# Graph attention with hidden layer norm: a unit of projections moved whole between two transposes, a second buffer of probabilities, and another order on VectorE and ScalarE

### Which function is being tuned?

```python
h = jnp.maximum(_layernorm(x, axis=-1), 0.0)
qkv = (h @ w_qkv).reshape(b, n, 3, H, hd).transpose(2, 0, 3, 1, 4)
q, k, v = (qkv[0], qkv[1], qkv[2])
attn = jnp.einsum('bhnd,bhmd->bhnm', q, k) * scale
attn = jnp.where(adj[None, None] == 0, -jnp.inf, attn)
attn = jax.nn.softmax(attn, axis=-1)
o = jnp.einsum('bhnm,bhmd->bhnd', attn, v).transpose(0, 2, 1, 3).reshape(b, n, d)
o = o @ w_proj + b_proj
x = x + o + _layernorm(o) * ln_gamma + ln_beta
```

### Which lines change?

TensorE runs a slot's unit whole, between the transposes of the two heads, where it ran half of it behind each. The probabilities get a second buffer, in a part of w_stage that is free after the weights are prepared, so an exponential waits for the transposes of two slots ago. VectorE takes the order: scale the heads, mask the first head, low part of the first transposed head, mask the second, evict this slot's own unit (before: the unit of the slot before, ahead of the masking), statistics, reciprocals (once for two slots, in the middle of the even slot), low part of the second transposed head. ScalarE copies the unit's high part between the two exponentials, and the second transposed head behind both. The input's transposes are one tile a slot in slots 20 to 27, in the unit's bank. The DMA queue takes stores and loads of a slot ahead of the row sums, and some stores, loads and units have other slots.

```diff
--- before.py
+++ after.py
@@ -46,14 +46,14 @@
 
 
 SLOT = (
-    (("qk", 0, 3), 0), (("proj", 2), -1), (("qk", 1, 0), 0), (("proj", 3), -1),
-    (("qk", 1, 1), 0), (("proj", 4), -1), (("qk", 1, 2), 0), (("proj", 5), -1),
+    (("proj", 2), -1), (("qk", 0, 3), 0), (("proj", 3), -1), (("qk", 1, 0), 0),
+    (("proj", 4), -1), (("qk", 1, 1), 0), (("proj", 5), -1), (("qk", 1, 2), 0),
     (("proj", 6), -1), (("qk", 1, 3), 0), (("proj", 7), -1), (("qk", 2, 0), 0),
     (("qk", 2, 1), 0), (("qk", 2, 2), 0), (("qk", 2, 3), 0), (("v", 1, 0), 0),
     (("v", 1, 1), 0), (("v", 1, 2), 0), (("v", 1, 3), 0), (("qk", 3, 0), 0),
-    (("qk", 3, 1), 0), (("qk", 3, 2), 0), (("qk", 3, 3), 0), (("qk", 0, 0), 1),
-    (("qk", 0, 1), 1), (("qk", 0, 2), 1), (("v", 0, 0), 1), (("v", 0, 1), 1),
-    (("v", 0, 2), 1), (("v", 0, 3), 1), (("proj", 0), 0), (("proj", 1), 0),
+    (("qk", 3, 1), 0), (("qk", 3, 2), 0), (("qk", 3, 3), 0), (("v", 0, 0), 1),
+    (("qk", 0, 0), 1), (("qk", 0, 1), 1), (("v", 0, 1), 1), (("v", 0, 2), 1),
+    (("qk", 0, 2), 1), (("v", 0, 3), 1), (("proj", 0), 0), (("proj", 1), 0),
 )
 assert len(SLOT) == SLOTS
 
@@ -62,12 +62,12 @@
     (("qk", 1, 1), 0), (("qk", 1, 2), 0), (("qk", 1, 3), 0), None, None, None,
 )
 
-HT_AT = {21: 0, 22: 2, 23: 4, 24: 6}
+HT_AT = {20 + t: t for t in range(TILES)}
 
 STATS_AT = {12 + t: t for t in range(TILES)}
 
-LOAD_AT = {28: (0, 0), 29: (1, 0), 30: (2, 0), 31: (3, 0), 3: (4, -1), 5: (5, -1), 6: (6, -1), 8: (7, -1)}
-STORE_AT = {1: 0, 2: 1, 4: 2, 6: 3, 8: 4, 10: 5, 11: 6, 13: 7}
+LOAD_AT = {22: (0, 0), 23: (1, 0), 24: (2, 0), 25: (3, 0), 2: (4, -1), 4: (5, -1), 5: (6, -1), 7: (7, -1)}
+STORE_AT = {1: 0, 2: 1, 3: 2, 5: 3, 7: 4, 9: 5, 11: 6, 13: 7}
 
 
 def unit_at(s, first, last):
@@ -124,7 +124,7 @@
         k_lo = sb("k_lo", [P, 2, N], F16)
 
         v = sb("v", [P, 2, 2, TILES, 2 * P], F16)
-        probs = sb("probs", [P, 2, N], F32)
+        probs_even = sb("probs_even", [P, 2, N], F32)
         pt = sb("pt", [P, 2, 2, 2, TILES, 2 * P], F16)
         ot_hi = sb("ot_hi", [P, PAIRS, N], F16)
         ot_lo = sb("ot_lo", [P, PAIRS, N], F16)
@@ -150,11 +150,13 @@
 
 
         x_next = w_stage[:].rearrange("p k n -> p (k n)")[:, 0:TILES * D].rearrange("p (t n) -> p t n", t=TILES)
+
+        probs = (probs_even[:], w_stage[:].rearrange("p k n -> p (k n)")[:, TILES * D:].rearrange("p (h n) -> p h n", h=2))
         wo_stage = v[:, 1].rearrange("p e t n -> p (e t n)").bitcast(F32).rearrange("p (k n) -> p k n", k=KT)
         w_abs = ot_lo[:].rearrange("p a n -> p (a n)").bitcast(I32)
 
         w_qkv_abs = [tile.rearrange(axes).bitcast(F32)[:, 0:3 * D] for tile, axes in (
-            (ot_hi[:], "p a n -> p (a n)"), (ot_lo[:], "p a n -> p (a n)"), (probs[:], "p h n -> p (h n)"),
+            (ot_hi[:], "p a n -> p (a n)"), (ot_lo[:], "p a n -> p (a n)"), (probs_even[:], "p h n -> p (h n)"),
             (v[:, 0], "p e t n -> p (e t n)"))]
         w_part = sb("w_part", [P, KT], F32)
         w_top = sb("w_top", [P, 2], F32)
@@ -303,7 +305,7 @@
 
             def turn_sums(n):
 
-                sp.wait_ge(inverted, 2 * n + 2)
+                sp.wait_ge(inverted, n + 1)
                 since(sp, inv_back, 32 * (n - 1))
                 with nc.allow_non_contiguous_dma("one element for each row"):
                     sp.dma_start(inv_rows[n % 2].rearrange("h (s p) -> p (h s)", p=P),
@@ -321,11 +323,6 @@
                 if first:
                     sp.wait_ge(w_ready, KT)
                 for s in range(SLOTS):
-                    n = (b * SLOTS + s) // 2
-                    if s % 2 == 0 and n >= 1:
-                        turn_sums(n - 1)
-                    if s % 2 and n >= 1:
-                        spread_sums(n - 1)
                     if s in STORE_AT and not first:
                         store(b - 1, STORE_AT[s])
                     if s in LOAD_AT:
@@ -337,6 +334,12 @@
                             sp.wait_ge(done["ht"], count(("ht", TILES - 1), b))
                         for half in range(2):
                             load_x_next(b if last else b + 1, half)
+                    n = (b * SLOTS + s) // 2 - 1
+                    if n >= 0:
+                        if s % 2 == 0:
+                            turn_sums(n)
+                        else:
+                            spread_sums(n)
 
             for t in range(RING):
                 sp.dma_start(xt[:, t, :], x_tiles[t]).then_inc(x_loaded[t], 16)
@@ -384,17 +387,15 @@
                                                     start=(i == 0), stop=(i == 2))
                 last.then_inc(scores_ready, 1)
 
-            def transposes(g, h, ht_last=None):
+            def transposes(g, h):
 
                 m = 2 * g + h
                 pe.wait_ge(exp_ready, m + 1)
                 for half in range(2):
                     since(pe, pt_ready, 2 * m - 1 + half)
-                    if ht_last is not None:
-                        pe.wait_ge(read["ht"], ht_last + half)
                     for i in range(4):
                         t = half * 4 + i
-                        last = nc.tensor.transpose(ps_t[:, half, i, :], probs[:, h, t * P:(t + 1) * P], ident[:])
+                        last = nc.tensor.transpose(ps_t[:, half, i, :], probs[g % 2][:, h, t * P:(t + 1) * P], ident[:])
                     last.then_inc(transposed, 1)
 
             def values(b, w, c, part):
@@ -474,27 +475,24 @@
                 for s in range(SLOTS):
                     g = b * SLOTS + s
                     behind = s > 0 or not first
-                    ht = None if last else HT_AT.get(s)
                     here = unit_at(s, first, last)
                     if first and s == SLOTS - 2:
                         pe.wait_ge(w_ready, KT + 1)
                     scores(b, s)
-                    ht_before = None if last else HT_AT.get(s - 1)
                     if behind:
-                        transposes(g - 1, 0, None if ht_before is None else (b + 1) * TILES + ht_before + 1)
+                        transposes(g - 1, 0)
                     if here:
-                        do(here[0], 0, 2, b + here[1], before, ps_f[:])
+                        do(here[0], 0, 1, b + here[1], before, ps_f[:])
                     if behind:
                         transposes(g - 1, 1)
-                    if here:
-                        do(here[0], 1, 2, b + here[1], None, ps_f[:])
-                    if ht is not None:
-                        for i in range(2):
-                            pe.wait_ge(pt_ready, 2 * (2 * (g - 1) + 1) + i + 1)
-                            h_transposes(b + 1, ht + i, x_next[:, ht + i, :], ps_t[:, i].rearrange("p a n -> p (a n)"))
+                    values_of(b, s, first)
                     if here:
                         before = (here[0], b + here[1])
-                    values_of(b, s, first)
+                    if s in HT_AT and not last:
+                        t = HT_AT[s]
+                        pe.wait_ge(read[before[0][0]], count(*before))
+                        h_transposes(b + 1, t, x_next[:, t, :], ps_f[:])
+                        before = (("ht", t), b + 1)
 
             pe.wait_ge(ident_ready, 1)
             for t in range(TILES):
@@ -521,11 +519,12 @@
 
         @block.vector
         def _(dve):
-            def invert_sums(g):
-
-                dve.wait_ge(exp_ready, 2 * g + 2)
-                since(dve, inv_out, 16 * (g // 2 - 1))
-                nc.vector.reciprocal(inv_sum[:, g // 2 % 2, :, g % 2], row_sum[:, g % RING, :]).then_inc(inverted, 1)
+            def invert_sums(n):
+
+                dve.wait_ge(exp_ready, 4 * n + 4)
+                since(dve, inv_out, 16 * (n - 1))
+                nc.vector.reciprocal(inv_sum[:, n % 2].rearrange("p h s -> p s h"),
+                                     row_sum[:, 2 * n % RING:2 * n % RING + 2, :]).then_inc(inverted, 1)
 
             def low_transposed(g, h, j, chunk):
                 c, col = j // 2 % 2, j % 2 * P
@@ -615,31 +614,29 @@
             def batch(b, first, last):
                 for s in range(SLOTS):
                     g = b * SLOTS + s
-                    prior = unit_before(s, first, last)
+                    here, prior = unit_at(s, first, last), unit_before(s, first, last)
                     behind = s > 0 or not first
                     j, chunk = (s - 1) % TILES, b * (SLOTS // 2) + (s - 1) // 2
-                    if behind:
-                        invert_sums(g - 1)
                     if s % 2 and g >= 5:
                         scale_heads((g - 5) // 2)
-                    if prior:
-                        take(prior[0], b + prior[1], ps_f[:])
-                    if prior and prior[0][0] == "proj":
-                        o_statistics(prior[0][1], count(prior[0], b + prior[1]))
-                    two_ago = unit_before(s - 1, first, last) if s else None if first else (SLOT[SLOTS - 2][0], -1)
-                    if two_ago and two_ago[0][0] == "proj":
```

(33 more changed lines are left out.)

### What did one profiled run look like?

One profiled execution on the slowest core, in us unless ns is written; L12 is line 12 of the kernel. 1 busy time (PEld: TensorE's weight loads), 2 busy tenths in 40 slices (PEclk: granted clock), 3 DMA queues, 4 the chain that ended last, 5 costly groups with the idle time before them and its releaser, 6 DMA issues.

```text
span 4165.8 us, 90535 instructions
## 1 busy us (share of the span) xinstructions
PE 3957.3 (95%) x34816; PEld 2534.4 (61%) x34816; DVE 3431.2 (82%) x6174; ACT 2777.7 (67%) x5002; POOL 1055.6 (25%) x1541
## 2 busy tenths in 40 slices
PE   5999999999999999999999999999999999999997
PEld 3665666656666566665656656566565666656564
DVE  6888888888888888888888888888888888888877
ACT  5776766657666676766767667676676766667664
POOL 3114123140321303213041230412314032130313
PEclk9999999999999999999999999999999999999999
DMA  4013031130311303012030211303113031120401
GB/s 132 10 19 57 13 56 24 19 60 10 58 22 23 57 10 60 20 26 54 12 63 16 49 30 17 61 12 57 24 19 59 10 58 22 26 54 10 62 17 29
DMA packets 232907, 149.77 MB, mean 36 GB/s; under 512 B 148129, under 2 KB 180897, under 8 KB 232481
## 3 DMA queue, kind: packets, MB, share of 16 engines
q1 hardware_dynamic: 232480, 143.99, 18.5%
HBM read 109.84 MB, written 34.08 MB: 35 GB/s over the span
## 4 chain that ended last, share of the span: by engine, by line
PE 74%; DVE 16%; issue 5%; another core or an unknown queue 2%; DMA 2%; ACT 1%; DVEq 0%; POOL 0%; SPq 0%; POOLq 0%
PE ps_f L429 24%; PE ps_t L397 20%; PE ps_o L411 16%; PE ps_s L383 12%; DVE ps_s L544 6%; DVE pt L535 3%; PE ps_t L469 2%; ACT probs L785 1%; DVE q_lo L577 1%; DVE x_st L610 1%; DVE o_t L569 1%; DVE o_st L590 1%; DMA inv_rows<-inv_sum 1%; DVE norm_t L599 1%
## 5 line engine op out<-in xcount | busy, mean ns | idle before, releaser
L772 ACT ACTIVATE pt<-ps_t 128x512 f16<-128x512 f32 x2048 | 1135.1, 596 | 943.3 <-PE ps_t L397 893.9
L544 DVE CUSTOM_DVE_ANT_0 ps_s<-ps_s,mask,score_scale 128x1024 f32<-128x1024 f32 x1024 | 1316.6, 1286 | 239.9 <-PE ps_s L383 233.5
L535 DVE SCALAR_TENSOR_TENSOR pt<-ps_t,pt 128x512 f16<-128x512 f32 x2048 | 1312.7, 682 | 2.0 <-ACT pt L772 1.9
L397 PE MATMUL ps_t<-ident,probs 128*128 128x128 f32 x8192 | 1157.0, 282 | 123.9 <-DVE pt L535 122.9
L397 PEld LDWEIGHTS ps_t<-ident,probs 128*128 128x128 f32 x8192 | 869.8, 141 | 577.8 <-issue 506.0
L785 ACT ACTIVATE probs<-ps_s,neg_max 128x1024 f32<-128x1024 f32 x1024 | 1142.4, 1116 | 84.1 <-DVE neg_max L544 81.2
L884 POOL TENSOR_TENSOR ot_lo<-o_f,ot_hi 128x256 f16<-128x256 f32 x256 | 171.5, 670 | 2366.3 <-ACT ot_hi L778 2259.9
L411 PE MATMUL ps_o<-pt,v 128*64 128x256 f16 x12288 | 768.3, 275 | 0.6 <-DVE o_f L551 0.6
L411 PEld LDWEIGHTS ps_o<-pt,v 128*64 128x64 f16 x12288 | 631.1, 110 | 172.0 <-issue 93.0
L383 PE MATMUL ps_s<-k_hi,q_lo 64*128 64x512 f16 x2048 | 393.9, 381 | 7.0 <-ACT probs L785 7.0
L429 PE MATMUL ps_f<-ht_lo,w_hi 128*128 128x512 f16 x1012 | 384.9, 380 | 10.1 <-DVE o_t L569 8.1
(11 more groups left out here) (108 smaller groups left out, 4045.1 us busy)
## 6 DMA issues: line engine op xcount, KB each, us to landing
xt<-in_x SPq DMA_DIRECT2D x128, 256.0 KB, 3.1
w_stage<-in_x SPq DMA_DIRECT2D x32, 1024.0 KB, 16.0
inv_b<-inv_rows SPq DMA_DIRECT2D x512, 64.0 KB, 3.5
out<-xt SPq DMA_DIRECT2D x120, 256.0 KB
pt<-in_adj SPq DMA_DIRECT2D x2, 2048.0 KB, 10.2
inv_rows<-inv_sum SPq DMA_DIRECT2D x256, 2.0 KB
w_stage<-in_L_gnn_w_qkv SPq DMA_DIRECT2D x4, 768.0 KB, 8.4
out<-w_stage SPq DMA_DIRECT2D x8, 256.0 KB
```

The costliest lines, as they stand in the source:

```text
L397: last = nc.tensor.transpose(ps_t[:, half, i, :], probs[:, h, t * P:(t + 1) * P], ident[:])
L535: nc.vector.scalar_tensor_tensor(out=pt[:, c, 1, h, tiles, col:col + P], in0=ps_t[:, half, :, :], scalar=P_SCALE, in1=pt[:, c, 0, h, tiles ...
L544: nc.vector.tensor_tensor_reduce(ps_s[:, h, :], ps_s[:, h, :], mask[:, j, :], score_scale[:], HUGE, ALU.add, ALU.min, neg_max[:, h:h + 1]) ...
L772: nc.scalar.activation(pt[:, c, 0, h, half * 4:half * 4 + 4, col:col + P], ps_t[:, half, :, :], ACT.Copy, scale=P_SCALE).then_inc(pt_high, 1)
```

### How long did it take before?

| what | value |
|---|---|
| median of 3 runs | 4169.44 us (4163.16 to 4174.89) |
| the profiled execution | 4167.64 us |
| its span | 4165.8 us |
| PE (TensorE matmul) busy | 3957.3 us, 95% |
| DVE (VectorE) busy | 3431.2 us, 82% |
| ACT (ScalarE) busy | 2777.7 us, 67% |
| POOL (GpSimd) busy | 1055.6 us, 25% |
| chain that ended last | PE 74%, DVE 16%, issue 5%, unknown queue 2%, DMA 2%, ACT 1% |
| granted TensorE clock | 0.997 of full speed |

### What was expected?

TensorE was taken to bound the kernel at 7.52 us a slot; 72 us from the new order, with the scaling's lateness unchanged, gave 4169 - 72 = 4097 us, 8 times in 10 within 4025 to 4190 us.

### Faster or slower?

Faster: a run takes 3.7% less time than it did.

The changed kernel takes 4016.19 us (median of 4 runs, 4010.63 to 4020.50) against 4169.36 us: ratio 0.963, 95% interval 0.961 to 0.965.

A forecast was written before the change was run, and what follows sets the result against it.

The forecast's parts named there:

- The change leaves every matmul and transpose in place, so only lost time can go: TensorE, whole kernel: a slot where nothing waits stays at 7.52 us; only time above that can be won.
- a ceiling of 135 us for the gain: TensorE's slots: about 8.4 us a batch above 7.52 us a slot, 135 us in 16 batches, is all that can go.
- VectorE's order, the unit as cover for the second transposes and the second buffer are worth 4.5 us a batch: VectorE, TensorE and ScalarE in each batch: masking first, whole-unit cover and exponential ahead win some 4.5 us, 72 us in all.
- scaling waits for the round trip of the row sums through memory, and that this lateness stays as it is: VectorE's scaling: waited 3.21 us in slot 7 for a 13.3 us round trip; lateness behind the input load taken as unchanged.
- The slower outcome that had been priced at 4195 us: Row sums queue behind the input load, scaling comes 8 to 10 us late in a batch; chance of slower 0.21.
- ScalarE gains by running an exponential ahead through the second buffer: ScalarE's exponentials: the second buffer lets one run ahead; part of the 4.5 us a batch, with no size of its own.

### Why was the prediction wrong?

**The main cause.** The kernel became 153 us faster, 102 us of it because the undisturbed slot, one in which the profile lists no wait, fell from 7.52 to 7.32 us (0.20 us in 512 slots). That slot had not been TensorE's own time. In the kernel before, TensorE's transposes of the second head write the half buffers that VectorE's low parts of the first head read, and they started when those were released: 0.136 us behind the release of the first half buffer, and 0.046 us behind that of the second. Both distances are the same to 0.001 us from the 5th to the 95th percentile of 511 slots, undisturbed and late ones alike, measured from the semaphore's update to the start of the half's first transpose. In the changed kernel the whole unit of 2.59 us stands ahead of these transposes, and the median distance is 1.36 us for the first half and 1.19 us for the second, so an undisturbed slot has no such wait left; the old 0.136 us stands in 49 of 504 slots.

The run that shows it kept the order of all engines and the unit in its two halves, and left out part of the work of VectorE's two low parts ahead of these transposes, so that each took some 0.42 us and not 0.68: the undisturbed slot fell to the same 7.32 us, and the kernel became 3.3% faster. With the unit cut in four pieces and nothing shortened the slot took 7.42 us, so it is not the number of pieces that costs. The 0.20 us are made up as follows, in undisturbed slots with the unit in two halves: from the start of the last matmul of the unit's first half to the first transpose 0.290 us before and 0.216 us without the wait, and from there to the next piece 0.999 us before and 0.873 us without it.

**"The change leaves every matmul and transpose in place, so only lost time can go": the step that failed.** What it counted as lost was only the time over 7.52 us a slot. It took a slot in which no wait was listed for TensorE's floor, and made of it a ceiling of 135 us for the gain; the kernel gained 153. The chain of before even showed the sign: the two pieces of transposes in one slot, the same eight instructions each, took 1.03 and 1.07 us. The timeline shows the second of them starting right behind VectorE's low parts:

```profile
2008.82 1.29 DVE L544 CUSTOM_DVE_ANT_0 ps_s<-ps_s,mask,score_scale 128x1024 f32<-128x1024 f32 x1 [1.24 <-PE ps_s L383]
...
2010.03 1.28 DVE L535 SCALAR_TENSOR_TENSOR pt<-ps_t,pt 128x512 f16<-128x512 f32 x2
...
2010.87 1.16 PE L397 MATMUL ps_t<-ident,probs 128*128 128x128 f32 x8
```

(timeline of before: start, length, instruction). The two low parts end at 2010.7 and 2011.3, the transposes start at 2010.87 and again at 2011.37. In the changed kernel:

```profile
2001.86 1.28 DVE L534 SCALAR_TENSOR_TENSOR pt<-ps_t,pt 128x512 f16<-128x512 f32 x2
...
2003.91 1.04 PE L398 MATMUL ps_t<-ident,w_stage 128*128 128x128 f32 x8
```

Here 2.05 us lie between the two starts, where there were 0.84. Why no wait was listed: the matmuls' ends in these rows are modelled and overlap the next start (a matmul of 512 columns is drawn 0.38 us long and the next starts 0.22 us later), so a gap of 0.07 us vanishes below the drawn end. The Trainium skill says of such an instruction in "Perfetto Trace Analysis", section "Tensor Engine Instruction (MATMUL, LD_WEIGHTS)", that its start is what the profiler reports and its end an estimate from its size. The traces here agree with it: the drawn ends lie behind the next starts.

**That VectorE's order, the unit as cover for the second transposes and the second buffer are worth 4.5 us a batch: the mechanism held in the slots it named, and the balance was 3.4 us.** Apart from the undisturbed slot's 0.20 us the slots gave a balance of about 55 us, where 72 had been forecast. Slots 1, 3 and 5, with evictions and statistics ahead of the masking before, fell from 7.78 to 7.32 us, and 7, 9 and 11 from 8.97, 9.02 and 8.11 to 7.32 us. What was put at nothing are the slots that became longer. Slot 2 rose to 8.94 us: two projections follow each other across the batch's end, GpSimd's steps of their layer norm fill the slot, and VectorE's standardising waits for them while the low part stands behind it in the new order (in 15 of 16 batches, 2.4 us each).

```profile
2028.52 1.27 POOL L896 TENSOR_TENSOR xt<-xt,norm_t 128x512 f32<-128x512 f32 x1
...
2029.90 0.55 DVE L598 TENSOR_SCALAR norm_t<-o_t,o_mv,o_aff 128x512 f32<-128x512 f32 x1 [2.43 <-POOL xt L896]
2030.36 1.28 DVE L534 SCALAR_TENSOR_TENSOR pt<-ps_t,pt 128x512 f16<-128x512 f32 x2
```

**That scaling waits for the round trip of the row sums through memory, and that this lateness stays as it is: the wait was misread, and the term was not nothing.** The 3.21 us that VectorE's scaling waited before the change were no wait for the broadcast, whose last completion came at 2147.83; what came last, at 2158.57, was TensorE's signal that the heads are ready. The whole execution before has two waits of the scaling for the broadcast, 9.8 us in all, and the changed kernel one, of 4.8 us. Yet the later reciprocals cost time by another way. With the reciprocals put back to the head of their slot the changed kernel had ratio 0.954 to the kernel before and not 0.966 (0.963 in its first measurement), some 40 to 50 us, and slots 8 and 10 fell from 8.66 and 8.13 to 7.32 us. Those slots were long because VectorE's masking waited 2 to 3 us in half of the batches, put down to an unknown queue, and with early reciprocals it does not wait there. So the change gives back a fifth to a quarter of what it could win by taking the reciprocals late. The slower outcome that had been priced at 4195 us, with scaling 8 to 10 us late behind the input load, did not occur.

**That ScalarE gains by running an exponential ahead through the second buffer: of little weight.** With one buffer the changed kernel has ratio 0.968 to the kernel before, against 0.966 and 0.963 with two.

**What of the change is needed together.** The whole unit alone made the kernel 1.3% slower, since the second exponential stood behind the later copy. With the exponential put ahead of that copy, but VectorE's old order and one buffer, it was 9.6% slower. In the changed kernel, which also evicts each slot's own unit in the middle of the slot and masks first, the whole unit costs nothing in an undisturbed slot. The second buffer is not what makes the difference; which of the other parts does stays open.

### What carries over to other kernels?

An undisturbed slot is not yet an engine's floor: add up the engine's own pieces at their shortest, and compare the start of each piece with the release of the buffer that it writes; a distance that is the same to a nanosecond or two in every slot is a wait, also where none is listed. Here such a wait went when the longest independent work was put between release and need. That paid only together with other orders on the other engines: alone, the same move made the kernel slower. So predict such a change as one ring of engines that wait for each other, and not as a sum of parts. And before a wait is priced, look at which of its semaphores came last: the wait that was priced here was for another engine, and moving the store through memory cost time where nobody waited for its data.

### What did the runs show of the hardware?

- A 2 KB store of single float32 elements (the turn of the row sums) took 9.0 us before the change and 9.1 us after it from its issue to that of the broadcast that waits for it (medians of 256; 7.7 to 12.5 us in all). The broadcast was issued 0.02 us behind the store's last completion (median of either run), so the 9 us are the store's own. The Trainium skill, "DMA: Bandwidth & Descriptors", section "Anatomy of one DMA — SWDGE (gpsimd) path", puts the fixed cost of a DMA at about 2 us, most of it the write's receipt. That is another path to issue a DMA than the one here; these traces show over four times as much for element-wise writes to DRAM, and the measurement decides.
- Two or three times a batch in the changed kernel TensorE's semaphore came about 2 us late, and VectorE and ScalarE then started together:

```profile
2089.94 1.09 PE L398 MATMUL ps_t<-ident,w_stage 128*128 128x128 f32 x8
...
2091.99 1.08 ACT L769 ACTIVATE pt<-ps_t 128x512 f16<-128x512 f32 x2 [2.97 <-PE ps_t L398]
...
2092.07 1.29 DVE L543 CUSTOM_DVE_ANT_0 ps_s<-ps_s,mask,score_scale 128x1024 f32<-128x1024 f32 x1 [2.22 <-remote]
```

  The trace's semaphore updates show the scores' signal at 2091.90 though the last scores matmul started by 2089.63, and the completions of an output store at 2091.90 to 2092.11, with no update of any kind from 2089.55 to 2091.90. VectorE's scaling waited for such signals 20 times before the change, 61.6 us in all, and the 3.21 us that were taken for the round trip of the sums are one of them: in all 20 the last semaphore was TensorE's, and it came 1.7 us or more after the end that is drawn for the last values matmul. All 38 waits of the masking in the changed kernel ended 10.3 to 11.8 us after the latest turn of the row sums was issued, and the 20 of before 10.0 to 12.0 us after it. With the reciprocals at the head of their slot the masking's waits of this kind fell to 9, 17.3 us in all, from 44 and 111.9 us in the changed kernel's second profile (38 and 75.0 us in its first). That they hang on the DMA traffic of the sums and stores is likely from this; by what mechanism is open, and it was not tried.
